# The plan of a mixture of experts between two stages: fewer VectorE steps, zero rows written earlier, SBUF buffers laid out by last use

**Profiler page.** The page is one execution under the profiler, slowest core; times in us unless marked ns, Lnnn a source line. Parts: engine busy times, 40 slices in busy tenths (PEclk is TensorE's granted clock), DMA queues, the critical chain, the costliest instruction groups (busy, mean ns, idle before and its releaser), DMA issues. The chain is left out here.

```text
span 1652.6 us, 48792 instructions
## 1 busy us (share of the span) xinstructions
PE 1527.4 (92%) x15450; PEld 1255.7 (76%) x15451; DVE 1068.2 (65%) x2621; ACT 862.3 (52%) x2489; POOL 872.4 (53%) x991
## 2 busy tenths in 40 slices
PE   6999999999999999999999999999973699999997
PEld 5777777777777777777777777777752588888886
DVE  2566767776777766767776776766665455555554
ACT  5666656666665666656666665666640223232322
POOL 4556655665566666655665566666642133333333
PEclk9999999999999999999999999999995899999999
DMA  4122221221221222121221211222137333333332
GB/s 140 56 69 72 60 70 60 62 78 60 69 62 60 67 72 65 60 70 60 63 77 60 70 61 60 67 73 64 58 98 244 77 56 52 57 51 57 51 56 40
DMA packets 89517, 115.89 MB, mean 70 GB/s; under 512 B 9616, under 2 KB 74640, under 8 KB 89360
## 3 DMA queue, kind: packets, MB, share of 16 engines
q1 hardware_dynamic: 70240, 84.78, 17.4%
q0 software_dynamic: 17520, 30.35, 9.0%
q10 hardware_dynamic: 1728, 0.37, 0.1%
HBM read 79.61 MB, written 35.86 MB: 70 GB/s over the span
## 5 line engine op out<-in xcount | busy, mean ns | idle before, releaser
L433 ACT ACTIVATE prob<-score_ps,neg_max 128x257 f32<-128x257 f32 x512 | 239.0, 475 | 102.3 <-DVE neg_max L726 100.5
L401 ACT COPY prob_t<-bank 128x512 f32<-128x512 f32 x256 | 150.3, 587 | 201.7 <-PE bank L1133 199.0
L588 POOL TENSOR_TENSOR ctx_lo<-ctx_sb,ctx_hi 128x516 fp32r<-128x516 f32 x128 | 167.5, 1309 | 161.6 <-ACT ctx_hi L382 161.0
L726 DVE TENSOR_REDUCE neg_max<-score_ps 128x2 f32<-128x514 f32 x256 | 176.4, 689 | 76.9 <-PE score_ps L1121 76.9
L733 DVE TENSOR_TENSOR k_lo<-bank,k_hi 128x258 fp32r<-128x258 f32 x256 | 107.7, 421 | 124.9 <-ACT k_hi L390 124.9
L1133 PE MATMUL bank<-ident_sb,prob 128*128 128x128 f32 x1024 | 168.6, 287 | 0.0
L267 POOL TENSOR_TENSOR phi_heads<-qk_phi,head_mask_sb 128x1024 f32<-128x1024 f32 x32 | 89.0, 2783 | 149.5 <-DVE qk_phi L925 149.5
L526 ACT CAST hid_hi<-score_ps 128x512 fp32r<-128x512 f32 x71 | 41.6, 586 | 206.7 <-PE score_ps L1344 206.7
L390 ACT CAST k_hi<-bank 128x258 fp32r<-128x258 f32 x256 | 98.2, 384 | 73.1 <-PE bank L1102 70.8
L1133 PEld LDWEIGHTS bank<-ident_sb,prob 128*128 128x128 f32 x1024 | 107.9, 141 | 35.3 <-issue 0.2
L1028 DVE TENSOR_TENSOR hid_lo<-score_ps,hid_hi 128x512 fp32r<-128x512 f32 x71 | 49.1, 692 | 126.4 <-ACT hid_hi L526 126.4
(11 more groups left out here) (170 smaller groups left out, 4232.5 us busy)
## 6 DMA issues: line engine op xcount, KB each, us to landing
ctx_sb<-ctx_t SPq DMA_DIRECT2D x128, 257.0 KB, 3.2
phi_heads<-w_expert SPq DMA_DIRECT2D x32, 384.0 KB, 3.3
w_rest<-phi_heads SPq DMA_DIRECT2D x32, 384.0 KB, 2.3
expert_lo<-w_rest POOLq DMA_DIRECT2D x8, 1536.0 KB, 10.9
xe<-routed SPq DMA_DIRECT2D x71, 129.0 KB
x_ln<-x SPq DMA_DIRECT2D x32, 128.0 KB, 2.5
x_res<-x SPq DMA_DIRECT2D x32, 128.0 KB, 2.8
out<-x SPq DMA_DIRECT2D x32, 128.0 KB, 1.7
```

The source lines that it names most:

```text
L401: nc.scalar.copy(prob_t[:, v % 2], pt_ps[:].rearrange("p (g m n) -> p g m n", g=2, m=2))\
L433: nc.scalar.activation(prob[:, g], score_ps[:, half, 0:M], ACT.Exp, bias=neg_max[:, 2 * v + half:2 * v + half + 1], scale=1.0, accum_out=r ...
L588: nc.gpsimd.tensor_tensor(ctx_lo[:, b % 2], ctx_sb[:], ctx_hi[:, b % 2].bitcast(f32), ALU.subtract).then_inc(ctx_lo_out, 1)
L726: nc.vector.tensor_reduce(neg_max[:, 2 * v:2 * v + 2], score_ps[:, :, 0:M], AX, ALU.max, negate=True)\
```

**Old kernel.**

| | before |
|---|---|
| median of 3 runs | 1654.79 us |
| the profiled execution's own time | 1654.41 us |
| its span in the profile | 1652.6 us |
| TensorE busy | 1527.4 us (92%) |
| VectorE busy | 1068.2 us (65%) |
| ScalarE busy | 862.3 us (52%) |
| GpSimd busy | 872.4 us (53%) |
| mean traffic over the span | 70 GB/s |

**Reference program.**

```python
x = x + cross_attention(layernorm(x), ctx)
x = x + linear_attention(layernorm(x), mask)
logits = layernorm(x) @ Wg                          # 8 experts
top_vals, top_idx = top_k(logits, 2)
weights = softmax(top_vals) spread over the 8 experts by top_idx
for e in range(8):
    u, v = x_ln @ W1[e], x_ln @ W2[e]               # 256 -> 512
    y = (u * sigmoid(u) * v) @ W3[e]                # 512 -> 256
    out = out + y * weights[..., e][..., None]
x = x + out
```

**Change tried.** Four things change. The plan is computed for all experts at once: the running sum over experts is one masked product and one reduction, and the comparison of all 71 tiles with 7 expert ends is one instruction on 128x497 elements. The zero rows are written in iteration TILES + 1, from the `row_next` that the tile before last leaves, two tiles (256 rows) for each expert in place of one, and the last tile's scatter waits for them. The row numbers (first `plan_out`) are given out ahead of the expert digits (second). The attention buffers are allocated in another order, `Wo` of the linear attention has a buffer of its own, and the loads of `expert_lo` wait for other events.

```diff
-WQ1, WO1, WQ2, WK2, WV2, WO2 = range(6)
+WQ1, WO1, WQ2, WK2, WV2 = range(5)
-EARLY, MIDDLE = 3, 6
+AFTER_ATTENTION, AFTER_LINEAR, AFTER_WO2, AT_END = (0, 1, 2), (3, 4, 5), 6, 7
...
-        x_ln1 = att("x_ln1", [P, D])
+        x_ln1, causal_sb, bias_qk_sb, head_mask_sb, x_res, qk_min and others: same sizes, other places
-        w_sb = att("w_sb", [P, 6, C, D])
+        w_sb = att("w_sb", [P, 5, C, D])
+        wo2_sb = att("wo2_sb", [P, C, D])
...
+            def zero_behind():
+                sp.wait_ge(taken_out, 1)
+                for e in range(E):
+                    row = sp.value_load(plan_i[0:1, 2, e:e + 1], min_val=0, max_val=SPARE - 2 * P)
+                    sp.dma_start(routed[bass.ds(row, 2 * P), :].rearrange("(k p) r -> p k r", k=2),
+                                 padding[:].unsqueeze(1).broadcast_to([P, 2, ROW])).then_inc(zero_in, 16)
...
+                if isinstance(i, int) and i == TILES:
+                    sp.dma_start(routed[SPARE:SPARE + P, :], padding[:]).then_inc(zero_in, 16)
+                    sp.dma_start(out[TILES], padding[:, 0:D]).then_inc(zero_in, 16)
+                if isinstance(i, int) and i == TILES + 1:
+                    zero_behind()
...
-            sp.dma_start(routed[SPARE:SPARE + P, :], padding[:]).then_inc(zero_in, 16)
-            sp.dma_start(out[TILES], padding[:, 0:D]).then_inc(zero_in, 16)
-            sp.wait_ge(taken_out, 1)
-            for e in range(E):
-                row = sp.value_load(plan_i[0:1, 2, e:e + 1], min_val=0, max_val=SPARE - P)
-                sp.dma_start(routed[bass.ds(row, P), :], padding[:]).then_inc(zero_in, 16)
             sp.wait_ge(plan_out, 1)
             sp.wait_ge(routed_out, 32 * TILES)
             sp.wait_ge(zero_in, 16 * (E + 2))
...
-                        for e in range(EARLY):
+                        for e in AFTER_ATTENTION:
                             load_rest(e)
                     if isinstance(i, int) and i == TILES + 1 and u == 0:
-                        pool.wait_ge(nt_done, TILES)
+                        pool.wait_ge(av_done, TILES)
                         pool.wait_ge(x1b_done, TILES)
-                        for e in range(EARLY, MIDDLE):
+                        for e in AFTER_LINEAR:
                             load_rest(e)
...
-                    if isinstance(i, int) and i == TILES + 1 and u == 4:
+                    if isinstance(i, int) and i == TILES + 1 and u == 3:
                         pool.wait_ge(wo2_done, TILES)
-                        load_rest(MIDDLE)
+                        load_rest(AFTER_WO2)
...
                         pool.wait_ge(rows_ready, i - 1)
+                        if isinstance(i, int) and i == TILES + 1:
+                            pool.wait_ge(zero_in, 16 * (E + 2))
                         for r in range(TOPK):
                             pool.indirect_dma_start(routed, ... slot[:, r:r + 1] ...)
...
             pool.wait_ge(routed_out, 32 * TILES)
             pool.wait_ge(x2_stored, 16 * TILES)
-            for e in range(MIDDLE + 1, E):
-                load_rest(e)
+            load_rest(AT_END)
...
+                    if isinstance(i, int) and i == TILES and u == 9:
+                        nc.vector.tensor_copy(taken, row_next[:]).then_inc(taken_out, 1)
+                        plan_constants()     # memset of expert_pad, the 8x8 mask not_after
...
-            nc.vector.tensor_copy(taken, row_next[:]).then_inc(taken_out, 1)
-            (count, tiles, 7 steps of the running sum, skip, memset, row_of)
-            for e in range(E - 1):
-                step(nc.vector.tensor_scalar(passed, tile_row_sb[:], end[:, e:e + 1], None, ALU.is_ge))
-                step(nc.vector.tensor_tensor(expert_of, expert_of, passed, ALU.add))
-                step(nc.vector.scalar_tensor_tensor(row_of, passed, skip[:, e:e + 1], row_of, ALU.mult, ALU.add))
-            (3 steps for the spare row, 4 for the digits)
-            nc.vector.tensor_copy(plan_i[:, 1], row_of).then_inc(plan_out, 1)
+            step(nc.vector.scalar_tensor_tensor(tiles_i, row_next[:], float(P - 1), base, ALU.add, ALU.subtract))
+            step(nc.vector.tensor_scalar(tiles_i, tiles_i, 7, None, ALU.logical_shift_right))
+            step(nc.vector.tensor_copy(n_tiles, tiles_i))
+            step(nc.vector.tensor_tensor(not_after[:], not_after[:], n_tiles ..., ALU.mult))
+            nc.vector.tensor_scalar(skip, n_tiles, float(-P), float(REGION), ALU.mult, ALU.add)
+            step(nc.vector.tensor_reduce(end, not_after[:], AX, ALU.add))
+            nc.vector.tensor_scalar(behind[:], tile_row_sb[:], end[:, E - 1:E], float(SPARE), ALU.is_ge, ALU.mult)
+            step(nc.vector.tensor_tensor(passed, tile_row_sb ..., end[:, 0:E - 1] ..., ALU.is_ge))   # 71 x 7
+            step(nc.vector.tensor_reduce(expert_of, passed, AX, ALU.add))
+            step(nc.vector.tensor_tensor(passed, passed, skip[:, 0:E - 1] ..., ALU.mult))
+            step(nc.vector.tensor_reduce(row_of[:], passed, AX, ALU.add))
+            step(nc.vector.scalar_tensor_tensor(row_of[:], tile_row_sb[:], float(P), row_of[:], ALU.mult, ALU.add))
+            nc.vector.scalar_tensor_tensor(plan_i[:, 1], ...).then_inc(plan_out, 1)
+            step(nc.vector.scalar_tensor_tensor(digits[:], after, float(E), expert_of, ALU.mult, ALU.add))
+            nc.vector.scalar_tensor_tensor(plan_i[:, 0], before, float(E * E), digits[:], ...).then_inc(plan_out, 1)
...
             pe.wait_ge(rest_in, 16 * E)
-            pe.wait_ge(plan_out, 1)
+            pe.wait_ge(plan_out, 2)
```

More of the change, by code:

```diff
@@ L86, in perceiver @@
         ctx_hi = att("ctx_hi", [P, 2, C, M_EVEN], f32r)
+        x_ln1 = att("x_ln1", [P, D])
         ctx_lo = att("ctx_lo", [P, 2, C, M_EVEN], f32r)
@@ L104, in perceiver @@
         row_sum = att("row_sum", [P, G, BT])
[L107 to L110, removed]
+        query_eye_sb = att("query_eye_sb", [P, NQ])
         expand_sb = att("expand_sb", [P, 64])
-        query_eye_sb = att("query_eye_sb", [P, NQ])
-        bias_qk_sb = att("bias_qk_sb", [P, 4])
         v_tail = att("v_tail", [P, C, B])
@@ L118, in perceiver @@
         o_tail = att("o_tail", [P, C, P])
-        x_res = att("x_res", [P, D])
         xn2 = att("xn2", [P, D])
@@ L122, in perceiver @@
         qk_phi = att("qk_phi", [P, 4, P])
-        qk_min = att("qk_min", [P, 4, P])
+        causal_sb = att("causal_sb", [P, P])
+        bias_qk_sb = att("bias_qk_sb", [P, 4])
+        head_mask_sb = att("head_mask_sb", [P, 2 * JH])
+        parity_sb = att("parity_sb", [P, 2])
+        fold_mask_sb = att("fold_mask_sb", [P, JH])
         phi_heads = att("phi_heads", [P, C, 2 * JH, P])
         a_t = att("a_t", [P, H, P])
+        x_res = att("x_res", [P, D])
         bias_sb = att("bias_sb", [P, 3, D])
@@ L128, in perceiver @@
         token_row_sb = att("token_row_sb", [P, 2])
-        w_sb = att("w_sb", [P, 6, C, D])
+        w_sb = att("w_sb", [P, 5, C, D])
+        qk_min = att("qk_min", [P, 4, P])
+        wo2_sb = att("wo2_sb", [P, C, D])
         merged = att("merged", [P, H, HD])
@@ L166, in perceiver @@
         piece = phi_heads[:].rearrange("p c j n -> p (c j n)")[:, 0:PIECE]
-        plan = sb("plan", [P, 7, MOE_TILES])
+        plan_small = sb("plan_small", [P, 3, E])
+        not_after = sb("not_after", [P, E, E])
+        expert_pad = sb("expert_pad", [P, MOE_TILES + 2])
+        row_of = sb("row_of", [P, MOE_TILES])
+        digits = sb("digits", [P, MOE_TILES])
+        behind = sb("behind", [P, MOE_TILES])
         row_info = sb("row_info", [P, MOE_TILES, 2])
@@ L177, in perceiver @@
         ye = [sb("ye", [P, D])[:], padding[:, 0:D]]
+        passed = hid[:, 0:MOE_TILES * (E - 1)].rearrange("p (t e) -> p t e", e=E - 1)
         expert_lo = sb("expert_lo", [P, E * W_EXPERT], f32r)
@@ L306, in _ @@
                 .then_inc(consts_in, 16)
-            sp.dma_start(w_sb[:, WO1:], w_attn[:, WO1:]).then_inc(later_in, 16)
+            sp.dma_start(w_sb[:, WO1:], w_attn[:, WO1:WV2 + 1]).then_inc(later_in, 16)
+            sp.dma_start(wo2_sb[:], w_attn[:, WV2 + 1]).then_inc(later_in, 16)
             load_ctx(0, 1)
             load_xres(0)
+            def zero_behind():
[4 more added lines that the diff above has]
+                                 padding[:].unsqueeze(1).broadcast_to([P, 2, ROW])).then_inc(zero_in, 16)
             def body(i):
                 att, nxt, rest, late = phases(i)
+                if isinstance(i, int) and i == TILES:
[3 more added lines that the diff above has]
+                    zero_behind()
                 if nxt:
@@ L880, in mask_scores, with step, plan_constants @@
                     .then_inc(sc2_out, 1)
+            n_steps = [0]
+            def step(ins):
+                n_steps[0] += 1
+                ins.then_inc(plan_step, 1)
+                dve.wait_ge(plan_step, n_steps[0])
+            n_tiles, end, skip = (plan_small[:, k] for k in range(3))
+            taken, tiles_i = plan_i[:, 2, 0:E], plan_i[:, 0, 0:E]
```

(39 more changed lines are left out.)

**Outcome.** About level: a run takes 0.17% less time than it did.

The changed kernel takes 1650.61 us (median of 14 runs, 1649.02 to 1652.32), the kernel before 1653.2 us in the same comparison (14 runs, 1651.61 to 1655.04). The ratio is 0.9983, 95% interval 0.9975 to 0.9991: the change is worth 2.6 us, or 0.17%, and the interval runs from 0.09 to 0.25%.

The account below looks back on a forecast made before the run. The second stage was taken as bound by TensorE, its start by the zero rows. Starting near 1284.5 instead of 1292.05 us, less about 0.3 us of VectorE work, gave 1654.8 - 7.3 = 1647.5 us, range 1643.5 to 1652.5 us.

Parts of the forecast that it names:

- The wait that ends last there is the zero rows.: Between the stages: last zero-row write issued at 1280.94 us takes 6.13 us, then the first tile loads in 4.05 us.
- The rival: Between the stages: scatter lands as late as before, weight load bounds TensorE's start at about 1290 us; 2 us gained.
- earns nothing by itself: Plan between the stages: ready at 1283.2 us, hidden behind the zero rows; at half the length it ends near 1277 us.
- The last scatter lands near 1277 us, the last weight load then takes 7 us, TensorE starts near 1284.5 us.: Between the stages: scatter issued at 1272.44 us lands near 1277 us instead of 1282.41 us; weights then take 7 us.
- The size of the gain in the gap, 7.5 us.: Between the stages: TensorE starts the second stage near 1284.5 us in place of 1292.05 us.
- About 0.3 us of new VectorE work in the drain.: In the drain: new VectorE work costs about 0.3 us, taken off the gain.
- The change leaves TensorE's work alone.: Second stage: bound by TensorE, whose work there the change doesn't touch; no time was added for it.
- new buffer places: In the 32 attention iterations: 0.4 us more each, 13 us against a gain of 7, 1661 us; slower had chance 0.04.

**Why the prediction was right in its time and too high in its gain.**

The forecast was 1647.5 us, a gain of 7.3 us; measured were 1650.61 us and a gain of 2.6 us. The time is inside the range and the direction is right, but the size is not: the gain of 0.17% falls, by its median, in the class "within 0.2%", which had been given a chance of 0.14 against 0.82 for more. The time also came out nearer than the gain by luck: the forecast started from 1654.8 us, a median of 3 runs, and 14 runs give 1653.2 us, so the base was 1.6 us too high and hid a third of the miss. The main cause of the measured outcome is the move of the zero rows, off the path between the stages: with them alone put back the kernel took 1654.18 us, the changed kernel 1650.79 us in the same comparison, 3.4 us. The rest of the change added some 1.7 us, the new addresses of the second stage took 2.2 us away. The gain came out smaller than forecast for three reasons: a gap (the time from the issue of the first of the two last scatters to TensorE's first matmul of the second stage) that had been read from one long example, a scatter and a weight load that took longer than forecast, and a second stage that became 2.3 us slower.

- **"The wait that ends last there is the zero rows."** Right, though by little: in the profile of the kernel before, the first tile, which waited for them, came 0.3 us after the last weight load, which took 9.2 us where the forecast gave it 7. With the zero rows late, TensorE starts the second stage 18.0, 18.1 and 19.6 us after the issue of the first of the two last scatters (three kernels); with them early 12.8, 13.6, 13.75 and 14.55 us (four executions with the new plan). The rival, that the scatter lands as late as before and only 2 us are gained, did not come true, near as 2.6 us are to it: the scatter landed 5.7 us after its issue in place of 9.7 us.
- **The shorter plan "earns nothing by itself".** Right, and it went further than said: with the old plan put back into the changed kernel the time is 0.9981 of the kernel before, where the changed kernel has 0.9982 and 0.9983, and TensorE starts 13.70 us after the scatter. The old plan is ready 10.4 us after that scatter in place of 4.1 us, and the first tile that waits for it comes 0.6 us after the weights.
- **The last scatter lands near 1277 us, the last weight load then takes 7 us, TensorE starts near 1284.5 us.** The mechanism is right: landed at about 1276.35 us, 7.67 us for the load, start at 1284.39 us. The agreement of the start is luck: the profiled execution of the changed kernel was 1.55 us ahead already when it copied the last tile's logits. Without that, it would have started near 1286 us, and other executions with the zero rows early did start at 1286.3, 1286.7 and 1286.9 us. Counted from the issue of the scatter, this step was too short: it had 4.6 us to the landing and 7 us for the weights, 12.1 us in all, and the executions show 5.2 to 6.7 us, 7.1 to 7.7 us, and 13.7 us in the mean.
- **The size of the gain in the gap, 7.5 us.** This step failed in its size. It was the difference of a forecast start and one profiled start, 1292.05 us, and that execution had a gap of 19.6 us, of which another execution of the same instructions shows 18.0 us. The means of the groups above are 18.6 and 13.7 us: the gap gave 4.9 us. Of the 2.6 us too many, 1.0 us lie in the long example of the kernel before and 1.6 us in the short forecast of the kernel after.
- **"About 0.3 us of new VectorE work in the drain."** Right: in the profile of the kernel before, `qk_phi` follows the end of ScalarE's exponential by 0.04 us, after by 0.36 us, with the three new small operations ahead of it.
- **The change leaves TensorE's work alone.** True of the work, false of its time, and this step was missing in the sum. The new plan tensors are 480 bytes smaller than the old one, so the buffers of the second stage that are allocated behind them lie 480 bytes lower, and each of its 71 tiles takes 4.893 us in place of 4.860 us, 2.3 us in all. The changed kernel with 480 unused bytes put in takes 1648.45 us and has 4.860 us again; the kernel before with 480 bytes taken out takes 1655.85 us and has 4.893 us. The forecast did name new buffer places as the strongest way to a slower kernel, but put the cost on the 32 attention iterations, at 0.4 us each. They show none: the logits of tile 30 are copied at 1235.6 to 1238.6 us in six executions with the new attention layout, 1237.4 us in the mean, and at 1237.0 and 1238.1 us in two with the old one.

The sum by the profiles: 4.9 us from the gap, less 2.3 us from the second stage, is 2.6 us, the difference of the medians. That it meets to the tenth is luck, as gaps of one kind differ by up to 1.7 us. The sum by the medians of four kernels in one comparison: the kernel before 1653.66 us, with the new addresses 1655.85 us (2.2 us more), with the rest of the change but late zero rows 1654.18 us (1.7 us less), with the zero rows early 1650.79 us (3.4 us less). So of some 5 us that were gained at equal addresses the zero rows gave two thirds, and where the other third comes from stays open.

**What to carry to other kernels.**

When a chain between two stages is shortened, price the gain from several executions of the gap and not from the one that was profiled: one profile here was 1.6 us off on a term of 5 us. When a change resizes any tensor, look at the start addresses of everything that is allocated after it; 32 unused bytes are worth as much here as most of the change's net gain. And of the things that TensorE waits for between the stages only the last to end is worth work, so long as the next one is not close behind: the plan's 11.8 us of VectorE steps could have stayed, while the zero rows were worth moving only because the scatter and the weight load, which ended just 0.3 us ahead of them, came earlier too.

**What the runs showed of the hardware that was not expected.**

- **The pace of the matmuls changed with the SBUF start addresses of their operands.** The matmuls of the second stage read the type fp32r. With the moved buffers of the stage at addresses that leave 32 when divided by 64 (`expert_lo` at 130592, or at 130144) a tile takes 4.860 us; with a remainder of 0 (130112) it takes 4.893 us, 0.7% more, with the same instructions and TensorE busy throughout. `expert_hi` kept a remainder of 32 in all. The three kernels with 4.860 us and the four with 4.893 us repeat this within 0.001 us. These are the only three positions tried, so that the remainder by 64 decides is the simplest reading and not shown. Which of the moved buffers carries the cost (`expert_lo`, `xe_hi`, `hid_hi` and their low halves, which TensorE reads, or those that only the other engines use) was not tried, and no reason for it is shown. The Trainium skill ("SBUF — State Buffer", section on who interferes with whom) says that TensorE's two read ports are shared with no one. No run here changes what the other engines do in the second stage; what was changed are addresses alone, and the pace moved with them.
- **A load beside a large one took twice as long.** The 129 KB of the first tile took from 1277.11 to 1281.67 us when issued 0.5 us after a 1536 KB weight load, 2.41 us when issued 5.3 us after one, in its last 2 us, and 2.10 us when issued as one had just landed (the zero rows alone put back). The Trainium skill ("DMA: Bandwidth & Descriptors", section on issuing engines and queues) says that transfers of all issuers run on the same 16 DMA engines and interleave, and the three durations agree with it.
